# Router and expert tiles turned from two stored f16 halves instead of from fp32 rows

## The chip, the cores and the metric

The kernel runs on one core of one Trainium2 chip. The metric is the device time of one execution in microseconds. The core has TensorE (PE, with weight loads as PEld), VectorE (DVE), ScalarE (ACT), GpSimd (POOL), SyncE (SP, here only an issuer of DMAs) and 16 DMA engines.

## The reference

A graph layer and then a mixture of experts, both residual, over 12,500 rows of 256 features:

```python
def _layernorm(x, axis=-1, eps=1e-05):
    m = jnp.mean(x, axis=axis, keepdims=True)
    v = jnp.var(x, axis=axis, keepdims=True)
    return (x - m) / jnp.sqrt(v + eps)
# graph layer: agg = zeros.at[dst].set(x[src]); h = concat(x, agg) @ W.T + b
x = x + _L0_gnn_ref(_layernorm(x, axis=-1), edge_index, L0_gnn_W, L0_gnn_b)
x = x + _L0_ffn_ref(_layernorm(x, axis=-1)[None], ...)[0]
# the second one, with 8 experts and top 2, on tokens [N, 256]:
logits = tokens.astype(jnp.float32) @ router_w.astype(jnp.float32).T
probs = jax.nn.softmax(logits, axis=-1)
rw, re = jax.lax.top_k(probs, TOP_K)
rw = rw / jnp.maximum(rw.sum(-1, keepdims=True), 1e-12)
combine = jnp.zeros((N, E), tokens.dtype).at[jnp.arange(N)[:, None], re].set(rw)
out = tokens
for e in range(E):
    h = jax.nn.gelu(tokens @ w1[e] + b1[e], approximate=False)
    y = h @ w2[e] + b2[e]
    out = out + combine[:, e:e + 1] * y
```

## The kernel before, in words

The order on every engine is written out by hand; engines meet through counting semaphores, and an engine does its instructions strictly in the order of the code. There are 98 token tiles of 128 rows. Four stages follow one another.

**Edge and node stage** (to about 433 us). One-hot matmuls find the last edge of each node, and the graph layer's matmuls leave its aggregated part in the DRAM table `agg_rows`. The change doesn't touch it.

**Router stage** (about 436 to 584 us), the first stage the change touches. The 98 tiles go in 15 pieces (`PIECES`): 13 of 7 tiles, one of 4, one of 3. For each piece n, POOL gathers 7 tiles from `agg_rows` by indirect DMAs (line 504) into one of two buffers. DVE adds them to `xs` (line 1208), takes the statistics (lines 1212 and 1215), then waits for ACT's square root (line 675, `std_ready`) and makes the reciprocal and the negated mean (lines 1219 and 1220, `ln_ready`). ACT then writes the normalised rows of each tile as fp32 into `t32` (line 682, two pieces deep, `t_ready`). As soon as a tile is there, PE turns it by two fp32 transposes (line 840), ACT copies the turned tiles, two at a time, from PSUM to `tT` (line 670), and PE multiplies them with the router weights in fp32 (line 829). SP stores each piece's rows to the DRAM table `tok_rows` (line 420); a `t32` buffer may be written again once its store has landed (`rows_stored`). The table's rows hold 256 fp32 values and four more (1,040 bytes). `route` (lines 1180 to 1199) picks the top two of 28 tiles at a time on DVE: twice between pieces (after pieces 5 and 9), twice at the end (28 and 14 tiles).

**Placing** (584 to 629 us). DVE and PE give each token a slot among 125 expert tiles, one tile for one pair of experts; the list of rows `gidx` ends it. The four further values of a row go to `tok_rows` here (line 422).

**Expert stage** (629 us to the end). A loop takes 8 tiles per turn, as a software pipeline. In step j PE does the first layer of tile j (24 f16 matmuls, line 928), turns tile j+2 by two fp32 transposes (`tile_in`, line 894), and does the second layer of tile j-2 (14 matmuls of 256 columns, lines 938 and 943). The first layer takes tokens in two f16 halves: ACT rounds the turned tile to the high half (`high_tokens`, line 707) and DVE subtracts that from PSUM for the low half (`low_tokens`, line 1319). The hidden values are split in the same way (lines 712 and 1325); DVE combines the result (lines 1331, 1335 and 1338). POOL gathers the rows of tile j+8 (line 508) and scatters the finished rows (line 519).

## Time and profile before

| | |
|---|---|
| median of 3 runs | 1038.36 us (1037.43 to 1041.5) |
| the profiled execution | 1040.73 us, span 1038.7 us |
| PE, PEld busy | 885.9 us (85%), 811.9 us (78%) |
| DVE, ACT, POOL busy | 829.3 (80%), 569.0 (55%), 469.2 us (45%) |
| mean granted TensorE clock | 0.899 of 2.4 GHz |
| chain that ended last | PE 60%, DVE 25%, issue 6%, POOL 4% |
| DMA | 103.26 MB, mean 99 GB/s |

The shares are means over stages with different limits, so each stage has to be read by itself: the router stage and the expert stage have rows of their own below. A busy time of PE is modelled and is not the same as PE at its peak.

### The profile page before, as it was taken

How to read it: one execution, taken by the hardware profiler on the slowest of the kernel's cores; microseconds unless marked ns; L12 is line 12 of the kernel's file. 1: busy time of each engine (PE TensorE's matmuls, PEld its weight loads, DVE VectorE, ACT ScalarE, POOL GpSimd, SP SyncE). 2: the span in 40 equal slices, each digit the busy share in tenths (PEclk: the TensorE clock that was granted, in tenths of full speed). 3: DMA queues.
4: the chain of work that ended last, by engine and by line, in shares of the span. 5: the costliest groups of instructions: out<-in, count | busy, mean ns of one | idle time of the engine just before them, and what ended most of it. 6: DMA issues, size and time to landing. Idle time of an engine off the chain costs nothing.

```text
span 1038.7 us, 28747 instructions
## 1 busy us (share of the span) xinstructions
PE 885.9 (85%) x9598; PEld 811.9 (78%) x9599; DVE 829.3 (80%) x1801; ACT 569.0 (55%) x1565; POOL 469.2 (45%) x529
## 2 busy tenths in 40 slices
PE   0488888888887999649898746999999999999997
PEld 0477777777786899549898636999999999999996
DVE  6999999999958887656785894777777777777776
ACT  2345555555545766246556344665666656666564
POOL 9000000000037667577774003666667666676663
PEclk9889999999998999855555578999999999999999
DMA  6960000000025665456665171222222222222230
GB/s 195 301 225 21 30 20 30 20 30 20 31 85 173 202 184 161 121 152 204 201 206 176 38 7 47 79 81 78 78 78 74 77 75 82 80 76 79 79 65 12
DMA packets 78990, 103.26 MB, mean 99 GB/s; under 512 B 22505, under 2 KB 64482, under 8 KB 78938
## 3 DMA queue, kind: packets, MB, share of 16 engines
q0 software_dynamic: 21408, 54.87, 18.7%
q1 hardware_dynamic: 57530, 47.73, 16.3%
q8 instruction: 28, 0.46, 0.2%
q14 instruction: 24, 0.20, 0.1%
HBM read 62.12 MB, written 44.02 MB: 102 GB/s over the span
## 4 chain that ended last, share of the span: by engine, by line
PE 60%; DVE 25%; issue 6%; POOL 4%; DMA 2%; ACT 2%; DVEq 1%; POOLq 0%; ACTq 0%
PE bank L928 16%; PE bank L943 15%; DVE arena L1040 8%; PE bank L748 7%; PE bank L771 6%; DVE arena L1027 6%; PE bank L829 3%; POOL arena L504 3%; PE bank L894 3%; PE bank L938 3%; PE bank L783 2%; PE bank L792 2%; PE bank L840 2%; DVE big L1208 1%; DVE arena L1047 1%
## 5 line engine op out<-in xcount | busy, mean ns | idle before, releaser
L492 POOL DMA_INDIRECT arena<-key_rows,cid x98 | 93.8, 957 | 308.6 <-DVEq L1135 271.8
L943 PE MATMUL bank<-w2s,arena 128*128 x1500 | 197.8, 273 | 0.0
L928 PE MATMUL bank<-arena,w1s 128*128 128x128 f16 x3000 | 190.5, 221 | 6.3 <-issue 5.4
L928 PEld LDWEIGHTS bank<-arena,w1s 128*128 x3000 | 179.0, 98 | 13.4 <-issue 8.9
L519 POOL DMA_INDIRECT out<-arena,gidx x125 | 133.8, 1070 | 112.6 <-DVE arena L1338 95.0
L508 POOL DMA_INDIRECT arena<-tok_rows,gidx x125 | 121.8, 974 | 104.2 <-DVE gidx L1314 66.5
L943 PEld LDWEIGHTS bank<-w2s,arena 128*128 128x128 f16 x1500 | 146.5, 98 | 17.2
L748 PE MATMUL bank<-arena 125*128 125x100 bf16 x1600 | 84.0, 216 | 75.2 <-DVE arena L1040 75.2
L748 PEld LDWEIGHTS bank<-arena 125*128 125x128 bf16 x1600 | 80.2, 102 | 83.8 <-DVE arena L1040 47.3
L771 PE MATMUL bank<-wgs,arena 128*128 128x256 f16 x1176 | 144.2, 274 | 0.0
L720 ACT ACTIVATE arena<-bank,b1s 128x128 f32<-128x128 f32 x500 | 141.6, 372 | 1.5 <-PE bank L928 1.5
L707 ACT ACTIVATE arena<-bank 128x256 f16<-128x256 f32 x125 | 47.9, 383 | 159.4 <-PE bank L894 159.4
L771 PEld LDWEIGHTS bank<-wgs,arena 128*128 128x128 f16 x1176 | 115.5, 98 | 19.4
L1027 DVE TENSOR_TENSOR arena<-arena 125x4096 bf16<-125x4096 bf16 x50 | 114.3, 2287 | 1.6 <-PE bank L748 1.1
L504 POOL DMA_INDIRECT arena<-agg_rows,gat x98 | 94.6, 965 | 38.5 <-issue 28.4
L1319 DVE TENSOR_TENSOR arena<-bank,arena 128x256 f16<-128x256 f32 x125 | 53.1, 425 | 68.5 <-ACT arena L707 68.5
L1325 DVE TENSOR_TENSOR arena<-arena 128x512 f16<-128x512 f32 x125 | 87.2, 698 | 11.3 <-ACT arena L712 5.1
L829 PEld LDWEIGHTS bank<-rws,arena 128*128 128x128 f32 x392 | 90.0, 333 | 6.3 <-ACT arena L670 6.3
L1040 DVE TENSOR_TENSOR arena<-arena 125x1600 bf16<-125x1600 bf16 x100 | 92.3, 986 | 0.0
L829 PE MATMUL bank<-rws,arena 128*128 128x8 f32 x392 | 85.4, 345 | 3.4 <-ACT arena L670 3.3
L712 ACT ACTIVATE arena<-arena 128x512 f16<-128x512 f32 x125 | 77.7, 622 | 0.1
L840 PE MATMUL bank<-ident,arena 128*128 128x128 f32 x196 | 55.2, 431 | 25.1 <-ACT arena L682 25.1
(215 smaller groups left out, 1470.1 us busy)
## 6 DMA issues: line engine op xcount, KB each, us to landing
agg_rows<-arena SPq DMA_DIRECT2D x49, 256.0 KB, 2.2
tok_rows<-arena SPq DMA_DIRECT2D x13, 896.0 KB, 4.7
big<-x SPq DMA_DIRECT2D x6, 1792.0 KB, 15.0
arena<-w SPq DMA_DIRECT2D x16, 256.0 KB, 4.0
arena<-tok_rows,gidx POOLq DMA_INDIRECT x125, 2.8
out<-arena,gidx POOLq DMA_INDIRECT x125, 2.5
big<-x SPq DMA_DIRECT2D x1, 1664.0 KB
arena<-key_rows,cid POOLq DMA_INDIRECT x98
```

The lines of the kernel that those rows point to most:

```text
L492: gp.indirect_dma_start(er[:, b % 2, s, :], None, key_rows, bass.IndirectOffsetOnAxis(cid[:, t:t + 1], 0)).then_inc(er_full[b % 2], 16)
L504: gp.indirect_dma_start(pg[:, n % 2, s, :], None, agg_rows, bass.IndirectOffsetOnAxis(gat[:, t:t + 1], 0)).then_inc(pg_full[n % 2], 16)
L508: gp.indirect_dma_start(xg[:, j % DEPTH, :], None, tok_rows, bass.IndirectOffsetOnAxis(gidx[:, j:j + 1], 0)).then_inc(xg_full[j % DEPTH], 16)
L519: gp.indirect_dma_start(out, bass.IndirectOffsetOnAxis(gidx[:, j:j + 1], 0), ob[:, j % 4, :], None, bounds_check=N - 1, oob_is_err=False). ...
L720: last = sc.activation(h32[:, u % 2, at:at + P], bank[2 + u % 2][:, at:at + P], ACT.Gelu, bias=b1s[:, ds(e[x], 1), f], scale=1.0 / SCALE)
L748: last = mm(bank[4][:, h * TP:(h + 1) * TP], oh_lo[:, at, :, c % 2], oh_hi[:, at, :, c % 2], start=(c == 0), stop=(c == GC - 1))
L771: last = mm(to[:, h * D:(h + 1) * D], a[:, k, h * D + c * P:h * D + (c + 1) * P], wgs[:, w, c, half * D:(half + 1) * D], start=(not early ...
L829: last = mm(to, tT[:, m % 2, h * D + c * P:h * D + (c + 1) * P], rws[:, c, :], start=(c == 0), stop=(c == 1))
L928: last = mm(bank[2 + u % 2][:, at:at + P], parts[x, w, c, f], a[:, u % 4, c * P:(c + 1) * P], start=(n == 0), stop=(n == 5))
L943: last = mm(to, a[:, u % 4, at:at + P], parts[x, w, c], start=False, stop=(n == 5))
L1027: ve.tensor_tensor(oh_lo[:, of, :, :], iota[0:CH, :, :].unsqueeze(1).broadcast_to([CH, GC // 2, P, 2]), lo7[:, ds((2 * d + h) * GC, GC)].r ...
L1040: last = ve.tensor_tensor(oh_hi[:, :, a * H2:(a + 1) * H2, :], oh_2, oh_1[:, :, a:a + 1, :].broadcast_to([CH, GC, H2, 2]), ALU.mult)
```

## The change

The rows are kept three times over in the same buffer and table row: as 256 fp32 values (for the result), as 256 f16 values (the high half), and as 256 f16 values of the remainder (the low half). A table row grows from 1,040 to 2,064 bytes.

- Router stage: after the fp32 rows of a whole piece are written, ACT makes the high halves in one instruction (new line 690, `th_ready`), and DVE the low halves in one instruction (new line 1209, `low_rows`, `tl_ready`). `low_rows(n-1)` stands in DVE's order between the statistics of piece n and its reciprocal. PE turns a tile by four f16 transposes once the whole piece's low halves are there, ACT copies each tile's four turned quarters (512 f16 values) by itself, interleaved with the next piece's rows, and PE makes the logits with six f16 matmuls in place of two fp32 ones. The piece's store waits for `tl_ready` and is twice as large.
- The router weights are scaled by 64 and split into two f16 halves (three small DVE instructions before the first piece); the exponential takes the scale out again.
- Expert stage: PE turns the stored halves by four f16 transposes; one DVE copy of 512 f16 values takes them from PSUM (`tokens_in`), in place of ACT's rounding and DVE's subtraction. The gathers bring 2,064 bytes per row.

```diff
-ROW = D + 4
+ROW = 2 * D + 4
+TB = 4
...
-        t32 = Arena(arena, arena_bytes).take([P, 2, B, D], f32)
+        rows = Arena(arena, arena_bytes).take([P, 2, B, 2 * D], f32)
+        split = Arena(arena, arena_bytes).take([P, 2, B, 2, 2 * D], f16)[:, :, :, 1, :]
...
             for n, (first, more) in enumerate(PIECES):
-                sp.wait_ge(t_ready, first + more)
-                sp.dma_start(tok_rows[first * P:(first + more) * P, 0:D].rearrange("(s p) d -> p s d", p=P),
-                             t32[:, n % 2, 0:more, :]).then_inc(rows_stored[n % 2], 16)
+                sp.wait_ge(tl_ready, n + 1)
+                sp.dma_start(tok_rows[first * P:(first + more) * P, 0:2 * D].rearrange("(s p) d -> p s d", p=P),
+                             rows[:, n % 2, 0:more, :]).then_inc(rows_stored[n % 2], 16)
...
+            def copy_transposed(t):
+                act.wait_ge(tt_ready, t + 1)
+                if t >= TB:
+                    act.wait_ge(lg_ready, t - TB + 1)
+                sc.activation(tT[:, t % TB, :, :].rearrange("p k r -> p (k r)"), transposed(t % 2),
+                              ACT.Copy).then_inc(tt_full, 1)
...
                 if n >= 2:
                     act.wait_ge(rows_stored[n % 2], 16 * (n // 2))
+                    act.wait_ge(tt_ready, sum(PIECES[n - 2]))
                 for s in range(more):
                     t = first + s
-                    sc.activation(t32[:, n % 2, s, :], xs[:, t, :], ACT.Identity, bias=nmr[:, t:t + 1],
+                    sc.activation(rows[:, n % 2, s, 0:D], xs[:, t, :], ACT.Identity, bias=nmr[:, t:t + 1],
                                   scale=rstd[:, t:t + 1]).then_inc(t_ready, 1)
-                    if n >= 1 and s == 1:
-                        copy_transposed(m)
-                        m += 1
...
+                    if n >= 1 and s >= 1:
+                        copy_transposed(first - PIECES[n - 1][1] + s - 1)
+                act.wait_ge(t_ready, first + more)
+                sc.activation(split[:, n % 2, 0:more, 0:D], rows[:, n % 2, 0:more, 0:D], ACT.Copy).then_inc(th_ready, 1)
+                if n >= 1:
+                    for t in range(first - PIECES[n - 1][1] + more - 1, first):
+                        copy_transposed(t)
...
-            def high_tokens(i, u):
-                wait_tile(act, xd_ready, i, u, 1)
-                wait_tile(act, h_ready, i, u, -3)
-                sc.activation(xth[:, u % 4, :], bank[u % 2][:, 0:2 * P], ACT.Copy).then_inc(xth_ready, 1)
...
+            for n, (first, more) in enumerate(PIECES):
+                pe.wait_ge(tl_ready, n + 1)
+                for s in range(more):
+                    t = first + s
+                    if t >= 2:
+                        pe.wait_ge(tt_full, t - 1)
+                    for k in range(4):
+                        last = nc.tensor.transpose(bank[t % 2][:, 0:D].bitcast(f16)[:, k * P:(k + 1) * P],
+                                                   split[:, n % 2, s, k * P:(k + 1) * P], identh[:, :])
                     last.then_inc(tt_ready, 1)
+                    if t >= 1:
+                        logit(t - 1)
...
+            def low_rows(n):
+                more = PIECES[n][1]
+                dve.wait_ge(th_ready, n + 1)
+                ve.tensor_tensor(split[:, n % 2, 0:more, D:2 * D], rows[:, n % 2, 0:more, 0:D],
+                                 split[:, n % 2, 0:more, 0:D], ALU.subtract).then_inc(tl_ready, 1)
...
                 step(last)
                 dve.sem_inc(var_ready, 1)
+                if n >= 1:
+                    low_rows(n - 1)
                 dve.wait_ge(std_ready, T // 2 + n + 1)
                 step(ve.reciprocal(rstd[:, of], std[:, of]))
...
-            def low_tokens(i, u):
-                wait_tile(dve, xth_ready, i, u, 1)
+            def tokens_in(i, u):
+                wait_tile(dve, xd_ready, i, u, 1)
                 wait_tile(dve, h_ready, i, u, -3)
-                ve.tensor_tensor(xtl[:, u % 4, :], bank[u % 2][:, 0:2 * P], xth[:, u % 4, :], ALU.subtract
-                                 ).then_inc(xtl_ready, 1)
+                ve.tensor_copy(xT[:, u % TB, :, :].rearrange("p k r -> p (k r)"), bank[u % 2][:, 0:D].bitcast(f16)
+                               ).then_inc(xt_full, 1)
```

On DVE, one full piece of the router stage stands so in the program before (the add, the statistics, the reciprocal and the negated mean):

```order
L1208 TENSOR_TENSOR big<-big,arena 128x256 x7
L1212 BN_STATS bst<-big 128x6 x7
L1215 BN_AGGR mv<-bst 128x2 x7
L1219 RECIPROCAL rstd<-std 128x7
L1220 SCALAR_TENSOR_TENSOR nmr<-mv,rstd 128x7
```

And so in the changed one, for piece n, where line 1209 is `low_rows` of piece n-1:

```order
L1217 TENSOR_TENSOR big<-big,arena 128x256 x7
L1221 BN_STATS bst<-big 128x6 x7
L1224 BN_AGGR mv<-bst 128x2 x7
L1209 TENSOR_TENSOR arena<-arena 128x7x256
L1230 RECIPROCAL rstd<-std 128x7
L1231 SCALAR_TENSOR_TENSOR nmr<-mv,rstd 128x7
```

The low halves of the piece before have come between the statistics and the two instructions that ACT's next piece waits for.

On ACT, one full piece before (the root, the rows of line 682 and the copies of line 670, each copy of two tiles or of one):

```order
L675 ACTIVATE std<-mv,eps 128x7
L682 ACTIVATE arena<-big,nmr,rstd 128x256 x2
L670 ACTIVATE arena<-bank 128x256
L682 ACTIVATE arena<-big,nmr,rstd 128x256 x5
L670 ACTIVATE arena<-bank 128x512 x3
```

And in the changed program the end of one piece and the start of the next (rows are line 685, copies line 672, the high halves line 690):

```order
L672 ACTIVATE arena<-bank 128x512
L685 ACTIVATE arena<-big,nmr,rstd 128x256
L672 ACTIVATE arena<-bank 128x512
L690 ACTIVATE arena<-arena 128x7x256
L672 ACTIVATE arena<-bank 128x512
L677 ACTIVATE std<-mv,eps 128x7
L685 ACTIVATE arena<-big,nmr,rstd 128x256 x2
L672 ACTIVATE arena<-bank 128x512
```

Four copies per piece of this piece's own tiles have become seven of the piece before, the high halves stand behind the last row of the piece, and one copy and the next root stand behind them.

## Rows read from the trace of the kernel before

**Rows 1.** The page's second part: granted TensorE clock in 40 slices of the span.
```profile
PEclk9889999999998999855555578999999999999999
```

**Rows 2.** The chain of waits from 455 to 582 us, its shares by line.
```profile
by line: PE bank L829 23.1%; POOL arena L504 14.4%; PE bank L840 13.3%; issue 9.6%; DVE big L1208 6.6%; DVE bst L1212 5.0%; ACT arena L682 4.0%; DVE big L1277 2.3%; DVE big L1281 2.1%; DMA arena<-agg_rows,gat 1.8%; DVE mv L1215 1.2%; DVE bi
```

**Rows 3.** Windows: length, busy us (count) PE, PEld, DVE, ACT, POOL, clock, DMA share, GB/s.
```profile
450.00:582.00 132.00, 121.08 (x581) 117.22 (x581) 93.01 (x367) 80.53 (x170) 83.38 (x87) 0.50 0.60 185
516.05:524.59 8.54, 8.54 (x43) 8.54 (x44) 5.79 (x23) 5.68 (x13) 6.69 (x7) 0.50 0.69 210
```

**Rows 4.** Timeline of PE, router stage: start, length, line, count.
```profile
519.40 1.09 PE L840 MATMUL bank<-ident,arena 128*128 128x128 f32 x4
521.89 1.72 PE L829 MATMUL bank<-rws,arena 128*128 128x8 f32 x8
```

**Rows 5.** Timeline of DVE, one full piece; in brackets idle time before and its releaser.
```profile
518.54 2.46 DVE L1208 TENSOR_TENSOR big<-big,arena 128x256 f32<-128x256 f32 x7 [1.27 <-DMA arena<-agg_rows,gat]
521.15 2.38 DVE L1212 BATCH_NORM_STATS2 bst<-big 128x6 f32<-128x256 f32 x7
523.57 0.58 DVE L1215 BATCH_NORM_AGGREGATE mv<-bst 128x2 f32<-128x6 f32 x7
525.40 0.20 DVE L1219 RECIPROCAL rstd<-std 128x7 f32<-128x7 f32 x1 [1.26 <-ACT std L675]
```

**Rows 6.** Timeline of ACT, router stage.
```profile
525.84 1.09 ACT L682 ACTIVATE arena<-big,nmr,rstd 128x256 f32<-128x256 f32 x2 [0.47 <-DVE nmr L1220]
527.10 2.55 ACT L682 ACTIVATE arena<-big,nmr,rstd 128x256 f32<-128x256 f32 x5
575.33 0.60 ACT L670 ACTIVATE arena<-bank 128x512 f32<-128x512 f32 x1 [0.91 <-PE bank L840]
575.82 0.29 ACT L675 ACTIVATE std<-mv,eps 128x3 f32<-128x3 f32 x1
```

**Rows 7.** Timeline of DVE: statistics of piece 1; first route's start, its end; last two routes.
```profile
459.70 0.58 DVE L1215 BATCH_NORM_AGGREGATE mv<-bst 128x2 f32<-128x6 f32 x7
...
496.48 0.38 DVE L1180 TENSOR_REDUCE big<-bank 128x28 f32<-128x224 f32 x1
...
502.41 2.43 DVE L1208 TENSOR_TENSOR big<-big,arena 128x256 f32<-128x256 f32 x7
...
576.43 0.38 DVE L1180 TENSOR_REDUCE big<-bank 128x28 f32<-128x224 f32 x1
...
583.77 0.27 DVE L1180 TENSOR_REDUCE big<-bank 128x14 f32<-128x112 f32 x1 [0.60 <-PE bank L829]
```

**Rows 8.** Groups by line (busy us, mean ns): splits of 512 values, a long ACT copy.
```profile
L712 ACT ACTIVATE arena<-arena 128x512 f16<-128x512 f32 x125 | 77.7, 622 | 0.1
...
L1325 DVE TENSOR_TENSOR arena<-arena 128x512 f16<-128x512 f32 x125 | 87.2, 698 | 11.3 <-ACT arena L712 5.1
...
L698 ACT ACTIVATE big<-big,pone 128x1750 bf16<-128x1750 bf16 x7 | 12.3, 1754 | 24.3 <-DVEq L1298 24.3
```

**Rows 9.** Timeline of PE, matmuls of 16-bit data at the lower clock.
```profile
583.66 2.40 PE L853 MATMUL bank<-ones,big 128*28 128x1 bf16 x84
...
634.58 2.74 PE L928 MATMUL bank<-arena,w1s 128*128 128x128 f16 x24 [0.70 <-issue]
```

**Rows 10.** The page's sixth part: DMA issues, count, size of one, us to landing.
```profile
tok_rows<-arena SPq DMA_DIRECT2D x13, 896.0 KB, 4.7
big<-x SPq DMA_DIRECT2D x6, 1792.0 KB, 15.0
```

**Rows 11.** Expert stage: the window of one tile, columns as in rows 3.
```profile
703.52:706.61 3.09, 3.09 (x42) 2.92 (x40) 2.40 (x6) 1.84 (x7) 2.01 (x3) 1.00 0.23 68
```

**Rows 12.** Timeline of PE and POOL, expert stage.
```profile
703.52 1.50 PE L928 MATMUL bank<-arena,w1s 128*128 128x128 f16 x24
704.86 0.39 PE L894 MATMUL bank<-ident,arena 128*128 128x128 f32 x2
705.08 0.27 PE L938 MATMUL bank<-arena,ones 128*128 x1
...
703.10 1.02 POOL L519 DMA_INDIRECT out<-arena,gidx  x1 [0.78 <-DVE arena L1338]
704.42 0.97 POOL L508 DMA_INDIRECT arena<-tok_rows,gidx  x1 [0.30 <-issue]
```

**Rows 13.** The page's fifth part: two gathers of other row sizes (1,000 and 1,040 bytes).
```profile
L492 POOL DMA_INDIRECT arena<-key_rows,cid x98 | 93.8, 957 | 308.6 <-DVEq L1135 271.8
...
L508 POOL DMA_INDIRECT arena<-tok_rows,gidx x125 | 121.8, 974 | 104.2 <-DVE gidx L1314 66.5
```

98 lines of the change are left out of this document (42 added, 56 removed).

## The prediction

> **What bounds the kernel now.** I read the clock by slices first, then the windows and the chain of waits of the router stage, then the three engines' timelines in one piece, and last one tile of the expert stage.
>
> The granted clock is eight tenths and more in most slices, but 0.5 from about 450 to 582 us [rows 1, 3]: the router stage runs at 1.2 GHz, although PE is busy for 121.08 of its 132 us. In its middle a full piece takes 8.54 us and PE is busy in all of it [rows 3]; the chain names its fp32 logits and transposes most (L829 23.1%, L840 13.3%), and behind them the gathers, L504 with 14.4% [rows 2]. DVE has 5.79 and ACT 5.68 us of work in the same piece. So the stage is bound by PE, closely followed by the gathers, and the other two have about 2.8 us of room per piece. But that room is only worth what the order of the waits leaves of it: ACT needs DVE's negated mean before it writes a piece [rows 6], DVE needs ACT's root before that [rows 5].
>
> In the expert stage one tile takes 3.09 us, PE is busy in all of it at full clock, DVE for 2.40, ACT for 1.84, POOL for 2.01 us [rows 11]. Only PE counts there.
>
> **Expert stage, part by part.** PE's two fp32 transposes take the time from 704.86 to 705.08, so 0.22 us; the 24 f16 matmuls of 128 columns before them take 703.52 to 704.86, 0.056 us each [rows 12]. Four f16 transposes are 4 x 0.056 = 0.223 us. Bounds: 0.22 us less (if they cost nothing) and, at a matmul of 256 columns' 0.109 us each (half of the fp32 pair's 0.22), 0.22 us more per tile; I take the row of the same shape and type, so the change is about +0.005 us x 125 = +0.6 us. ACT's rounding goes and DVE's subtraction becomes a copy of 512 f16 values. Its cost lies between nothing and the 0.698 us of L1325, 512 values from SBUF [rows 8]; at the upper end, even without taking the old subtraction off, DVE is at 2.40 + 0.70 = 3.10 us, with it taken off well inside 3.09. PE's work hides it. POOL issues one gather and one scatter of about 1 us each and waits 0.78 us for DVE [rows 12]; gathers of 1,000 and 1,040 bytes per row take 957 and 974 ns [rows 13], so the size hardly shows, and I add nothing for 2,064 bytes. Only the first gather's landing lies open, and I give it +0.5 us. The stage gains nothing and loses about 1 us.
>
> **Router stage: the work.** PE per tile: four f16 transposes at 2.74 / 24 = 0.114 us (128 columns, lower clock), six f16 logits of 8 columns between 2.40 / 84 = 0.029 and 0.114 us [rows 9]. So 0.63 to 1.14 us in place of half of (0.89 + 1.57) = 1.23 us (starts of neighbouring groups: [rows 4] and the spacing they show). I take the upper end; a piece is then 8.0 us of PE, down from 8.5.
>
> ACT per full piece: seven rows at 0.49 (2.55 for five, the last one's tail off) [rows 6] = 3.4; seven copies of 512 values, each 0.49 from its start to the next instruction's (575.33 to 575.82) = 3.4, where there were 2.1 us of them; the high halves, 1,792 values: at L698's rate 1.754 / 1750 x 1792 = 1.80 us; at L712's 512 values in 0.622 us, taken per value, 2.18 us at most [rows 8]; a straight line through 512 and 1,750 gives 1.79. I take 1.8. With the root 8.9 us.
>
> DVE per full piece: 5.8 as before and the low halves of 1,792 values. L1208 does 7 x 256 values of the same operation as seven instructions in 2.46 [rows 5], an upper end; L1325's 0.698 for 512 plus 1,280 values at one per 1.04 to 1.09 ns (the second from L1325 against L1208's 0.42 for 256) gives 2.03 to 2.09. I take 2.05.
>
> **Router stage: the path.** No engine is full with this. What is new is a ring: ACT can't start piece n's rows before the negated mean of n; DVE makes that only behind `low_rows(n-1)`; that waits for the high halves of n-1; those stand behind all seven rows of n-1 and six copies of the piece before. Once round:
> - rows and six copies: if ACT never waits, 7 x 0.49 + 6 x 0.49 = 6.4 us. PE gives a turned tile each 1.1 us at the slow end; two are ready when ACT comes to its first copy at 1.0 us, the third follows that copy's logits, the sixth is ready 6.0 us after ACT's start and copied at 6.45. I take 6.45;
> - ACT waits for its own last row to be written out before the high halves (0.59 alone against 0.49 in sequence): 0.1;
> - high halves 1.8, low halves 2.05;
> - reciprocal, negated mean and the way back to ACT: 525.40 to 525.84 = 0.44 [rows 5, 6].
>
> Sum 10.84 us per full piece, 2.3 more than 8.54. The last copy and the next root (0.8 us) lie beside the low halves.
>
> Now the stage. Piece 1's statistics end at 460.28 [rows 7], `low_rows(0)` is ready by then, so ACT starts piece 1 at 460.28 + 2.05 + 0.5 = 462.85. Eleven rounds later it starts piece 12, at 462.85 + 119.2 = 582.1, and two of the rounds hold a route: it takes 502.41 - 496.48 = 5.93 us of DVE [rows 7], and with the next add and statistics (5.6 us, rows 5) DVE is 11.5 us behind the negated mean, when the high halves were ready at 8.35: +3.2 each, so 588.5. Piece 13 starts at 599.3. It has 4 tiles, but ACT copies piece 12's seven behind it, at PE's pace, before the root of piece 14: +8.6 us, 607.9 (7.3 with fast logits). Piece 14: three rows and two copies 2.5, high halves of 768 values 0.9, low halves 1.0: the third route starts 4.5 us later, at 612.4. Before, it starts at 576.43. It and the small work behind it take 583.77 - 0.60 - 576.43 = 6.74 us, after which the last logits, ready at about 616.5, are waited for no more: the last route starts at 619.1 in place of 583.77 [rows 7]. That is +35.4 us. From there to the list of rows nothing changes.
>
> The three DVE instructions on the router weights are short and stand where DVE then waits for the first gather; without that cover they would cost under 1 us.
>
> Sum: 1040.73 (profiled execution, its span 1038.7) + 35.4 + 0.6 + 0.5 = 1077.2 us. The median before is 2.4 us below that execution, so I predict a median of 1075 us.
>
> **Two rules beside the rows.** The clock stays at 0.5 in the router stage while PE is 92% busy [rows 1, 3]. The Trainium skill (TensorE: Matmul & The Clock Gate, "What's actually happening") says that the half rate is the default and that activity releases it. By that rule the new f16 work might find the clock at 2.4 GHz, and the trace so far speaks against its plain reading. The clock case below is worked from rows.
>
> The larger store is the open transfer. 896 KB land in 4.7 us [rows 10] beside the gathers; twice that is 9.4 us, and the ring leaves 11.3 us from a store's issue to the wait for it (10.84 and the 0.44). The Trainium skill (DMA: Bandwidth & Descriptors, "Why small descriptors are slow") says that each packet carries a fixed cost of some cycles, so rows twice as long move more than as fast per byte; by its 3 cycles beside 32-byte beats the estimate is 9.0 us in place of 9.4. No row shows 2,048-byte rows being stored.
>
> **The rivals.**
> - The store binds the ring (0.13). For: the DMA engines are 0.69 busy in a piece of 8.54 us with 210 GB/s [rows 3]; the new piece moves 2.75 MB in 10.84 us, 254 GB/s, or 0.83. 1,792 KB loads took 15.0 us [rows 10], though several were queued at once. Against: the doubled 4.7 fits. It decides from a landing of 11.3 us; at 12.5 the ring is 12.05 and eleven rounds cost 13 us more, 1088; at 15.0, 1115.
> - PE gets the full clock in the router stage (0.10). ACT then never waits for PE (6.37 for 6.45), the logits are fast at the end, and the placing's matmuls run quicker: 11 x 0.08 + 1.3 + 1 to 2 us less, about 1071.
> - Larger gathers bind the expert stage (0.04). If POOL's issue grows with the bytes, 0.97 becomes 1.94, POOL needs 1.02 + 1.94 + 0.6 = 3.56 us per tile, +0.47 x 117 tiles = +55: 1130. It decides from 1.47 us. Rows 13 speak against it.
> - The other side (0.05): the ring isn't there, since the DVE and ACT work finds room beside PE, and PE's 8.54 us become 7 x 1.14 = 8.0. It needs the waits from high halves over low halves to the next mean to lie under something, and decides where they fit into 8.5 us. For: DVE and ACT have 2.8 us of room each. Against: that room doesn't lie where the two splits stand. Ten PE-bound pieces x 0.54 = 5 us less: 1033. In between (0.02): the gathers pace it and nothing changes.
> - My forecast, the ring at 10.5 to 11.2 us: 0.66, by itself 1067 to 1083.
>
> A difference within 0.5% (5 us) can't be told from none with this kernel. Faster: 0.04. Same: 0.03. Slower: 0.93. The range leaves out the far ends of the store and of the gathers below, and the other side above: 1062 to 1094.
>
> **What would show it.** Router stage: DVE's reciprocal idle before it no more on ACT's root; `low_rows` idle before it on ACT's line 690; rows of ACT (line 685) idle for 1.5 us on the negated mean; full pieces 10.8 us apart from start to start; L690 at 1.8 and L1209 at 2.05 us; the last route near 619 us. Store: landing under 11 us, no wait of ACT on it. Expert stage: 3.09 us per tile and no wait of PE. I am wrong if the pieces come 8 to 9 us apart, if ACT waits for the store, or if a tile of the expert stage isn't 3.1 us.

## The result and the profile after

The changed kernel takes 1075.76 us (median of 8 executions, 1073.42 to 1076.92), the kernel before 1040.26 us (8 executions on the same chip, 1037.43 to 1041.5). The ratio is 1.0343, with a 95% interval of 1.0329 to 1.0357: 35.5 us slower. The profiled execution took 1076.08 us, its span 1074.0.

First the page of the changed kernel: the clock in 40 slices, the HBM total, three groups of instructions, and the store.

```profile
PEclk9789999999989999555555558999999999999999
...
HBM read 78.50 MB, written 56.86 MB: 126 GB/s over the span
...
L507 POOL DMA_INDIRECT arena<-tok_rows,gidx x125 | 122.1, 977 | 115.8 <-DVE gidx L1326 78.0
...
L1331 DVE COPY arena<-bank 128x512 f16<-128x512 f16 x125 | 53.1, 425 | 90.8 <-PE bank L893 90.8
L838 PE MATMUL bank<-identh,arena 128*128 128x128 f16 x392 | 57.7, 304 | 81.9 <-DVE arena L1209 81.9
...
tok_rows<-arena SPq DMA_DIRECT2D x13, 1792.0 KB, 7.2
```

The router stage still shows a granted clock of 0.5, now over eight slices (six in [rows 1]). The new transposes (L838) wait 81.9 us for the low halves (L1209): PE has left the path there. The gather of the expert stage takes 977 ns where it took 974 [rows 13], although its rows are twice as long.

Then the windows of the changed kernel: the stretch of the router stage, one full piece, one tile of the expert stage. Columns as in [rows 3].

```profile
450.00:582.00 132.00, 56.29 (x731) 38.82 (x732) 100.06 (x322) 96.80 (x178) 94.99 (x84) 0.50 0.68 231
496.96:507.38 10.42, 5.36 (x72) 3.69 (x71) 7.58 (x24) 8.70 (x16) 8.29 (x8) 0.50 0.78 265
703.52:706.61 3.09, 3.09 (x46) 2.93 (x43) 2.38 (x6) 1.76 (x6) 1.99 (x3) 1.00 0.32 97
```

PE falls from 121.08 to 56.29 us of the 132, and the piece is longer all the same: 10.42 us for 8.54 [rows 3]. No engine is full in it. PE works 5.36 us, DVE 7.58, ACT 8.70 of 10.42. Where nobody is full, the time is a ring of waits, and the timelines show it. ACT in this piece (the alternating rows L685 and copies L672 between 498.43 and 502.31 are left out):

```profile
496.96 1.09 ACT L685 ACTIVATE arena<-big,nmr,rstd 128x256 f32<-128x256 f32 x2 [1.73 <-DVE nmr L1231]
497.96 0.57 ACT L672 ACTIVATE arena<-bank 128x512 f16<-128x512 f16 x1
...
502.80 0.59 ACT L672 ACTIVATE arena<-bank 128x512 f16<-128x512 f16 x1
503.28 1.70 ACT L690 ACTIVATE arena<-arena 128x1792 f16<-128x1792 f32 x1
504.86 0.60 ACT L672 ACTIVATE arena<-bank 128x512 f16<-128x512 f16 x1
505.34 0.32 ACT L677 ACTIVATE std<-mv,eps 128x7 f32<-128x7 f32 x1
```

DVE at the same time:

```profile
499.42 2.39 DVE L1221 BATCH_NORM_STATS2 bst<-big 128x6 f32<-128x256 f32 x7
501.84 0.58 DVE L1224 BATCH_NORM_AGGREGATE mv<-bst 128x2 f32<-128x6 f32 x7
505.01 2.02 DVE L1209 TENSOR_TENSOR arena<-arena 128x1792 f16<-128x1792 f32 x1 [2.60 <-ACT arena L690]
506.95 0.20 DVE L1230 RECIPROCAL rstd<-std 128x7 f32<-128x7 f32 x1
507.18 0.17 DVE L1231 SCALAR_TENSOR_TENSOR nmr<-mv,rstd 128x7 f32<-128x7 f32 x1
507.88 0.39 DVE L1183 TENSOR_REDUCE big<-bank 128x28 f32<-128x224 f32 x1 [0.53 <-PE bank L827]
```

Read the starts as one chain. Rows begin at 496.96; the high halves (L690) begin at 503.28; the low halves (L1209) at 505.01, and DVE had been idle for 2.60 us waiting for ACT; the reciprocal (L1230) at 506.95 and the next rows at 507.38. DVE has nothing to wait for at the reciprocal any more, where it waited 1.26 us for ACT's root before [rows 5]. ACT in its turn is idle for 1.73 us before the rows, on DVE's negated mean.

PE in the same piece, and at the start of the next one:

```profile
500.53 0.32 PE L827 MATMUL bank<-rwh,arena 128*128 128x8 f16 x6 [0.20 <-ACT arena L672]
500.71 0.59 PE L838 MATMUL bank<-identh,arena 128*128 128x128 f16 x4
...
507.09 0.61 PE L838 MATMUL bank<-identh,arena 128*128 128x128 f16 x4 [3.32 <-DVE arena L1209]
```

PE stands idle for 3.32 us until the low halves of the piece are there. The totals of the waits between 455 and 620 us (waiter, what it waited for, us in total, times, longest) and the chain of the same stretch by line say the same for all pieces:

```profile
PE bank L838 <- DVE arena L1209: 81.9, 14, 30.2
...
DVE arena L1209 <- ACT arena L690: 30.9, 11, 4.8
...
ACT arena L685 <- DVE nmr L1231: 24.6, 14, 2.2
...
DVE big L1217 <- DMA arena<-agg_rows,gat: 5.7, 1, 5.7
...
ACT arena L672 <- PE bank L838: 1.4, 3, 0.7
```

```profile
by line: ACT arena L672 16.2%; DVE arena L1209 15.5%; ACT arena L685 12.9%; ACT arena L690 9.8%; issue 6.5%; PE bank L838 5.3%; PE bank L827 5.1%; DMA arena<-agg_rows,gat 4.6%; DVE bst L1221 4.4%; DVE big L1217 4.3%; POOL arena L503 1.9%; D
```

The chain was led by PE (23.1% and 13.3% in [rows 2]); now ACT's copies, rows and high halves and DVE's low halves make 54.4% of it, PE 10.4%. No wait of ACT on a store occurs.

The last route starts at 617.57 us, the first gather of the expert stage at 662.96. The table below places the time of all kernels that ran by four numbers of their traces: ACT's first root (the router stage's start), the start of the last route (its end), the time from the first gather of the expert stage to the end of the span, and a full piece without a disturbance (the distance of two of ACT's roots, or of ACT's first rows). From the last route to the first gather it is 45.3 to 45.4 us in every one of them. The first root comes between 448.08 and 451.84 us, although the work ahead of it is the same but for a few short instructions, so a position alone is good to some 3 us; the time from the first root to the last route is the better measure of the stage. The experiments ran on three chips, where the kernel before took 1039.5 to 1039.9 us (medians).

| kernel | median us | ratio (95%) | first root | last route | first gather to end | full piece |
|---|---|---|---|---|---|---|
| before | 1040.26 | 1 | 451.54 | 583.77 | 409.5 | 8.54 |
| after | 1075.76 | 1.0343 (1.0329 to 1.0357) | 451.08 | 617.57 | 411.0 | 10.42 |
| e_bytes | 1046.20 | 1.0057 (1.0037 to 1.0077) | 450.63 | 588.83 | 410.1 | 8.5, beside rounds with longer gather waits of 9.1 to 10.5 |
| e_low1 | 1056.49 | 1.0158 (1.0129 to 1.0188) | 451.79 | 599.45 | 410.9 | 9.17 |
| e_high1 | 1061.34 | 1.0208 (1.0188 to 1.0228) | 448.27 | 602.47 | 411.1 | 9.14 |
| e_expert32 | 1073.84 | 1.0325 (1.0299 to 1.0352) | 449.63 | 616.18 | 410.3 | as after |
| e_store2 | 1098.54 | 1.0565 (1.0544 to 1.0587) | 450.42 | 639.13 | 411.0 | 10.9 to 15.2 |
| e_turn32_free | 1072.25 | 1.0307 (1.0286 to 1.0328) | 450.40 | 611.79 | 413.6 | 10.21 |
| e_turn32_free2 | 1065.68 | 1.0248 (1.0228 to 1.0268) | 451.23 | 604.17 | 413.7 | 8.48, beside rounds of 9.1 to 9.8 |
| e_turn32_free3 | 1059.20 | 1.0194 (1.0173 to 1.0214) | 450.35 | 598.46 | 413.4 | as e_turn32_free2 |
| e_ahead | 1068.14 | 1.0276 (1.0259 to 1.0293) | 451.50 | 609.60 | 410.8 | 9.33 |
| e_fill | 1056.33 | 1.0132 (1.0068 to 1.0196) | 451.84 | 605.69 | 409.5 | 9.2 to 11.6, with the clock |
| e_fill4 | 1039.18 | 0.9984 (0.9974 to 0.9995) | 448.08 | 584.44 | 409.4 | 8.0 to 11.6, with the clock |

So of the 35.3 us that the span grew, 33.8 lie ahead of the last route and 1.5 behind the first gather. From the first root to the last route it is 166.49 us, before 132.23: 34.3 more.

### The profile page after: what moved, and what is told of

Read it like the earlier page. It is cut to its first block, busy times and chain, and to the rows that moved or that the text cites. A ratio compares the mean times of both kernels' runs of the same rounds, so it can differ in the third digit from the quotient of the medians.

```text
span 1074.0 us, 29954 instructions
## 1 busy us (share of the span) xinstructions
PE 836.3 (78%) x10240; PEld 745.0 (69%) x10241; DVE 844.2 (79%) x1819; ACT 591.3 (55%) x1497; POOL 484.9 (45%) x529
## 4 chain that ended last, share of the span: by engine, by line
PE 55%; DVE 27%; ACT 6%; issue 6%; DMA 2%; POOL 2%; DVEq 1%; POOLq 0%; ACTq 0%
PE bank L928 16%; PE bank L943 15%; DVE arena L1040 8%; PE bank L746 6%; PE bank L769 6%; DVE arena L1027 6%; PE bank L893 3%; PE bank L938 3%; ACT arena L672 2%; DVE arena L1209 2%; PE bank L781 2%; ACT arena L685 2%; PE bank L790 2%; POOL arena L503 2%; ACT arena L690 2%
## 5 line engine op out<-in xcount | busy, mean ns | idle before, releaser
L928 PEld LDWEIGHTS bank<-arena,w1s 128*128 x3000 | 178.4, 98 | 14.7 <-ACT arena L720 10.5
L503 POOL DMA_INDIRECT arena<-agg_rows,gat x98 | 108.8, 1111 | 46.8 <-issue 34.1
L1331 DVE COPY arena<-bank 128x512 f16<-128x512 f16 x125 | 53.1, 425 | 90.8 <-PE bank L893 90.8
L838 PE MATMUL bank<-identh,arena 128*128 128x128 f16 x392 | 57.7, 304 | 81.9 <-DVE arena L1209 81.9
L838 PEld LDWEIGHTS bank<-identh,arena 128*128 128x128 f16 x392 | 33.8, 128 | 83.3 <-DVE arena L1209 52.9
L1347 DVE SCALAR_TENSOR_TENSOR arena<-bank,arena 128x256 f32<-128x256 f32 x125 | 60.5, 484 | 16.9 <-PE bank L943 5.5
L685 ACT ACTIVATE arena<-big,nmr,rstd 128x256 f32<-128x256 f32 x98 | 56.4, 594 | 25.1 <-DVE nmr L1231 25.1
```

Of the source, the lines that this page charges most:

```text
L503: gp.indirect_dma_start(pg[:, n % 2, s, :], None, agg_rows, bass.IndirectOffsetOnAxis(gat[:, t:t + 1], 0)).then_inc(pg_full[n % 2], 16)
L838: last = nc.tensor.transpose(bank[t % 2][:, 0:D].bitcast(f16)[:, k * P:(k + 1) * P], split[:, n % 2, s, k * P:(k + 1) * P], identh[:, :])
L928: last = mm(bank[2 + u % 2][:, at:at + P], parts[x, w, c, f], xT[:, u % TB, 2 * a + c, :], start=(n == 0), stop=(n == 5))
```

## The experiments

The theory was the ring: rows, high halves (ACT), low halves (DVE), negated mean, next rows. The rivals were the bytes (rows of 2,064 bytes in `tok_rows`: larger stores beside the gathers, larger gathers later), the turning itself, and the clock.

### Are the splits the ring? Low halves, then high halves, of one tile only

`e_low1` makes the low halves of the first tile of a piece only, `e_high1` the high halves of the first tile only; every instruction, wait and byte of the DMAs stays, and the halves that are left out are set to zero once, ahead of the first piece (two instructions, not shown here). (Both give up the halves of the other tiles, so their expert work runs on other values.)

```diff
 # e_low1, DVE
-ve.tensor_tensor(split[:, n % 2, 0:more, D:2 * D], rows[:, n % 2, 0:more, 0:D],
-                 split[:, n % 2, 0:more, 0:D], ALU.subtract).then_inc(tl_ready, 1)
+ve.tensor_tensor(split[:, n % 2, 0:1, D:2 * D], rows[:, n % 2, 0:1, 0:D],
+                 split[:, n % 2, 0:1, 0:D], ALU.subtract).then_inc(tl_ready, 1)
 # e_high1, ACT
-sc.activation(split[:, n % 2, 0:more, 0:D], rows[:, n % 2, 0:more, 0:D], ACT.Copy).then_inc(th_ready, 1)
+sc.activation(split[:, n % 2, 0:1, 0:D], rows[:, n % 2, 0:1, 0:D], ACT.Copy).then_inc(th_ready, 1)
```

> The changed kernel, where the low halves are made for the first tile of each piece alone (the others stay zero; this part is left out). Ring theory: the low halves' 1.94 us in the round become 0.4, but the last copy and the root, 0.8 us, now come later than they, so the round goes from 10.43 to about 9.25 us: 12 to 16 us less, about 1061. Bytes theory and a theory of PE's new f16 work: no change, 1075.

> The changed kernel, where ACT makes the high halves for the first tile of each piece alone (the others stay zero; this part is left out) and DVE's low halves are whole. The mirror of the run with the low halves cut. Ring theory: 1.73 us in the round become 0.4, so it goes from 10.43 to about 9.1 us; the last copy and the root (0.8 us) still lie under the low halves' 1.94: about 17 us less, 1056 to 1061. Bytes theory: no change, 1075.

`e_low1` took 1056.49 us, 19.3 less than after; the piece 9.17 us. DVE in it:

```profile
500.19 0.42 DVE L1209 TENSOR_TENSOR arena<-arena 128x256 f16<-128x256 f32 x1 [2.02 <-ACT arena L690]
500.86 0.20 DVE L1233 RECIPROCAL rstd<-std 128x7 f32<-128x7 f32 x1 [0.25 <-ACT std L677]
```

The low halves fall from 2.02 to 0.42 us, 1.60 less, and the piece gets shorter by 1.25. Most of the rest is the new wait of the second row: with DVE this quick, ACT's root, behind the last copy, is late by 0.25 us. That is the 0.8 us of copy and root that the prediction laid beside the low halves; they are covered only while the low halves last.

`e_high1` took 1061.34 us, 14.4 less; the piece 9.14 us, 1.28 less than 10.42. Either split is thus on the ring, and shortening either one shortens every plain round. Had one engine alone set the pace, only the shortening on that engine would have shown. The totals differ from what was expected (12 to 16 us less and about 17): 19.3 and 14.4, or 18.8 and 12.3 from the first root to the last route. The rounds with a route make most of the difference. They take 12.6 to 12.7 us in `e_low1`, 14.67 in `e_high1` and 14.63 in after: with a route, DVE's own work (route, add, statistics, low halves) leads the round, the low halves are part of it and the high halves are not.

### Are the bytes enough? The kernel before with rows of 2,064 bytes

Everything of the kernel before stays (fp32 transposes, no halves), only `tok_rows` gets 516 values per row, 512 of them stored from the buffers (the upper 256 are zeros, written once ahead of the pieces) and all gathered in the expert stage.

```diff
-ROW = D + 4
+ROW = 2 * D + 4
 ...
-sp.dma_start(tok_rows[first * P:(first + more) * P, 0:D].rearrange("(s p) d -> p s d", p=P),
-             t32[:, n % 2, 0:more, :]).then_inc(rows_stored[n % 2], 16)
+sp.dma_start(tok_rows[first * P:(first + more) * P, 0:2 * D].rearrange("(s p) d -> p s d", p=P),
+             rows[:, n % 2, 0:more, :]).then_inc(rows_stored[n % 2], 16)
```

> The kernel before, with the larger rows alone: a table row has 2,064 bytes, the store of a piece takes 512 values per row (the upper 256 are zeros written once ahead of the pieces) and the gathers bring 2,064 bytes. No halves are made. Ring theory: the kernel before plus 1 to 5 us (1.2 us of the expert stage at most, and one slow gather of the start as in the changed kernel), 1041 to 1045 us. Bytes theory: most of the 35 us, 1065 to 1075.

It took 1046.20 us, 6 more than before: far from the 1065 to 1075 of the byte theory, and 1 us above the range of the ring theory. DVE's waits from 455 to 600 us in this kernel, beside them the window from 470 to 510 us:

```profile
DVE big L1214 <- DMA arena<-agg_rows,gat: 22.8, 8, 4.1
...
470.00:510.00 40.00, 36.70 (x173) 34.79 (x172) 28.43 (x110) 22.89 (x49) 28.13 (x30) 0.50 0.85 294
```

and the same two of the kernel before:

```profile
DVE big L1208 <- DMA arena<-agg_rows,gat: 15.5, 8, 2.5
...
470.00:510.00 40.00, 37.62 (x180) 36.09 (x179) 29.80 (x115) 24.31 (x51) 30.18 (x32) 0.50 0.64 196
```

The stores raise the DMA share from 0.64 to 0.85, and DVE waits 7.3 us longer for the gathers over the stage; the last route starts 5.1 us later (6.0 counted from the first root). The expert stage costs 0.6 us more. So the bytes are a real but small part: about 6 of the 35.5 us, if they cost the same beside the ring, which no run shows by itself. The changed kernel points to less: there DVE waits for a gather only once between 455 and 620 us (5.7 us, in the list of waits above), in a round 3.3 us longer than the others.

### Does a busier queue bind? Every piece stored twice

```diff
 sp.dma_start(tok_rows[...], rows[:, n % 2, 0:more, :]).then_inc(rows_stored[n % 2], 16)
+sp.dma_start(more_rows[...], rows[:, n % 2, 0:more, :]).then_inc(rows_stored[n % 2], 16)
```

(`more_rows` is a second table, and the waits on `rows_stored` count 32.)

> The changed kernel with every piece stored twice (the second time to a table that nobody reads). The store of a piece landed in 7.2 us, the round leaves 10.9. My rival on the store said that it decides from 11.3 us on. Two stores should land in about 13 to 15 us, ACT's rows then wait 2 to 4 us per piece for them, and the time goes to 1100 to 1125. If DMA traffic rather than the wait cost the time, it would go up in proportion even below that bound, to well above 1110.

It took 1098.54 us, 22.8 more than after and just under the expected range. The window from 470 to 510 us, the landing of the second stores, and ACT's waits between 465 and 620 us:

```profile
470.00:510.00 40.00, 16.07 (x210) 11.07 (x210) 26.02 (x87) 24.70 (x48) 30.34 (x28) 0.50 1.02 380
...
more_rows<-arena SPq DMA_DIRECT2D x13, 1792.0 KB, 14.2
...
ACT arena L688 <- issue: 34.8, 8, 6.5
```

The DMA engines show a share of 1.02 and 380 GB/s; here they do bind. The second store lands after 14.2 us (median), and the round of after leaves 10.9. The profile puts most of ACT's waits down to "issue", but the store is what ends them: in 11 of the 13 pieces from the third on the first row starts 0.07 us after a second store has landed; the other two are rounds with a route. After has 0.78 and 265 GB/s in its piece, so one store per piece leaves room, and two don't.

### Does the f16 turn in the expert stage matter?

The stage goes back to fp32 transposes and the two splits behind them (lines of before), the router stage stays changed, and so do the rows' bytes.

```diff
-for k in range(4):
-    last = nc.tensor.transpose(bank[u % 2][:, 0:D].bitcast(f16)[:, k * P:(k + 1) * P],
-                               xg[:, u, D:2 * D].bitcast(f16)[:, k * P:(k + 1) * P], identh[:, :])
+for c in range(2):
+    last = nc.tensor.transpose(bank[u % 2][:, c * P:(c + 1) * P], xg[:, u, c * P:(c + 1) * P], ident[:, :])
 ... high_tokens on ACT and low_tokens on DVE as before, in place of tokens_in
```

> The changed kernel, with the expert stage turned as before: fp32 transposes of the row's fp32 part, ACT's rounding and DVE's subtraction; rows of 2,064 bytes. My step on the expert stage: PE's 3.09 us per tile hold with either, the four f16 transposes cost at most 0.01 us per tile more than the two fp32 ones: 1074 to 1076 us, no change. If the new expert stage costs or gains anything of its own, the difference shows here in full.

1073.84 us, 1.9 less than after; 1.4 of it lie ahead of the last route, where the two kernels are the same and the stage is equally long from its first root (166.55 and 166.49). From the first gather to the end 410.3 us, after 411.0, before 409.5. The f16 turn costs about 0.7 us over 125 tiles, the wider gathers the other 0.8: what ACT and DVE are spared there is worth nothing, since PE's 3.09 us per tile are unchanged. The kernels that share a form of this stage agree to 0.3 us (410.8 to 411.1 us for after and the four that differ from it only ahead of it), so 0.7 is small but there.

### Can the router turn from fp32, and the halves be made beside it?

Here the router stage turns tiles in fp32, as before, and the halves are only made for the table. DVE makes the low halves of piece n-1 behind the negated mean of n, not ahead of it.

```diff
-                if n >= 1:
-                    low_rows(n - 1)
                 dve.wait_ge(std_ready, T // 2 + n + 1)
                 step(ve.reciprocal(rstd[:, of], std[:, of]))
                 ve.scalar_tensor_tensor(nmr[:, of], mv[:, of, 0], -1.0, rstd[:, of], ALU.mult, ALU.mult
                                         ).then_inc(ln_ready, 1)
+                if n >= 1:
+                    low_rows(n - 1)
...
```

(PE's turning and ACT's copies go back to the form of before, the copies now behind the high halves; not shown here.)

> The changed kernel with the router turned as before (fp32 transposes and fp32 logits, tile by tile, as soon as a row is there). Both f16 halves are still made, stored and gathered, but the low halves of a piece stand behind the next piece's negated mean on DVE, so ACT's next piece no longer waits for them. Ring theory (the wait of a piece's rows on the low halves of the piece before costs the time): a round falls back to PE's 8.5 to 9.3 us, the upper end if the later store (it now has 6.5 us to land instead of 10.9, and took 7.2) is waited for; 1042 to 1052 us. Bytes theory (the larger store and gathers cost it): as the changed kernel, about 1075. Work theory (1.7 us more on ACT and 2.0 on DVE per piece cost it wherever they stand): about 1065 or more.

1072.25 us: a plain miss. I had expected the time to be near the kernel before, and by its number alone the run fits the rival that the work costs wherever it stands. ACT and PE in one piece show why; ACT first, then PE.

```profile
495.97 1.70 ACT L695 ACTIVATE arena<-arena 128x1792 f16<-128x1792 f32 x1
497.57 1.07 ACT L675 ACTIVATE arena<-bank 128x512 f32<-128x512 f32 x2
```

```profile
495.81 1.09 PE L843 MATMUL bank<-ident,arena 128*128 128x128 f32 x4
498.21 1.88 PE L832 MATMUL bank<-rws,arena 128*128 128x8 f32 x8 [1.30 <-ACT arena L675]
```

The high halves stood between the rows and the copies of turned tiles. PE had a pair turned (495.81 + 1.09 = 496.90), but the copy came behind the 1.70 us on ACT, and PE waited for it 1.30 us. The piece takes 10.21 us. I had taken away one ring and left a second one: rows, high halves, copy, logits. `e_turn32_free2` puts the high halves ahead of the last copy of a piece, when PE has all its turned pairs but one served:

```diff
-                sc.activation(split[:, n % 2, 0:more, 0:D], rows[:, n % 2, 0:more, 0:D], ACT.Copy).then_inc(th_ready, 1)
                 while m + 1 < len(TURNED) and TURNED[m + 1][0] == n:
+                    if m + 2 >= len(TURNED) or TURNED[m + 2][0] != n:
+                        act.wait_ge(t_ready, first + more)
+                        sc.activation(split[:, n % 2, 0:more, 0:D], rows[:, n % 2, 0:more, 0:D], ACT.Copy).then_inc(th_ready, 1)
                     copy_transposed(m)
                     m += 1
```

> As the run with the router turned in fp32 and the low halves behind the mean (1072), with one more move: ACT's high halves of a piece stand ahead of the last copy of that piece, where ACT waited 2.4 us for TensorE anyway, and no longer between the rows and the first copies. In that run the low halves were out of the way, but TensorE waited 1.3 to 1.9 us per piece for ACT's copies behind the high halves, and a piece took 10.2 us. Place theory (each split costs its length exactly where it stands between two steps that wait for each other, and nothing elsewhere): a piece takes 8.5 to 9.2 us, 1044 to 1053 us, of which 6 us are the larger rows. Work theory (the added ACT and DVE work costs wherever it stands): about 1070.

1065.68 us, between the two theories and nearer to that of the work: a miss too. Undisturbed pieces do take 8.48 us (roots of ACT at 483.36 and 491.84, 515.09 and 523.57, 533.41 and 541.89, 556.05 and 564.54), as before. The others don't. One gather came 6.0 us late (a round of 14.32). The rounds with a route take 14.15, where the kernel before takes 12.2: the 2 us of low halves now stand on DVE ahead of the route. And the store, which leaves behind the low halves, is waited for in 7 of the 13 pieces from the third on. ACT and DVE in one of them:

```profile
493.23 1.09 ACT L689 ACTIVATE arena<-big,nmr,rstd 128x256 f32<-128x256 f32 x2 [1.10 <-DVE nmr L1238]
```

```profile
492.39 0.17 DVE L1238 SCALAR_TENSOR_TENSOR nmr<-mv,rstd 128x7 f32<-128x7 f32 x1
```

The mean was done at 492.56, but the rows start at 493.23. The profile names DVE for the whole wait; the store of the piece before last was issued at 486.06 and took 7.1 us, so it landed 0.07 us ahead of the rows. The same 0.07 us stand between a landing and the rows in all 7, and these rows start 0.7 to 5.3 us behind their mean, 13 us in all. The expectation of `e_turn32_free` had named this wait, and it is what the place of the splits doesn't remove: the store has one round less the low halves to land, 6.5 us, and takes 7.4. At the end of the stage the wait is longest. ACT and, behind it, DVE at that place:

```profile
593.72 1.09 ACT L689 ACTIVATE arena<-big,nmr,rstd 128x256 f32<-128x256 f32 x2 [5.66 <-DMA tok_rows<-arena]
```

```profile
596.69 0.96 DVE L1218 TENSOR_TENSOR arena<-arena 128x768 f16<-128x768 f32 x1 [7.09 <-ACT arena L698]
597.57 0.39 DVE L1192 TENSOR_REDUCE big<-bank 128x28 f32<-128x224 f32 x1
```

The third route (597.57) stood behind `low_rows` of the last piece, which waited 7.09 us for the high halves, behind ACT's 5.66 us on the store. In the kernel before it starts at 576.43 [rows 7]. `e_turn32_free3` puts that last `low_rows` behind the route:

```diff
-            low_rows(len(PIECES) - 1)
             route(2)
+            low_rows(len(PIECES) - 1)
```

> As the run at 1065.7 (router turned in fp32, low halves behind the mean, high halves ahead of the last copy), with the last piece's low halves behind the third route on DVE. In that run the rounds without a route or a transfer in the way took 8.5 us as in the kernel before, but ACT waited 5.7 us for a store at the last piece, the low halves waited 7.1 us for ACT there, and the third route behind them. Place theory: the route starts 8 us earlier, the last route is then bound by the last logits: 4 to 6 us less, about 1061. If the end isn't bound there: no change, 1066.

1059.20 us, the last route at 598.46, 5.7 us earlier: about as expected. Its span is still 18.6 us longer than that of the kernel before. 14.7 of it lie ahead of the last route: waits for stores in 7 pieces (0.6 to 4.4 us each, 11.6 us in all, 4.4 of them at the end of the stage), one late gather, the low halves ahead of two routes; these overlap in part. 3.9 us lie behind the first gather. All three kernels that turn in fp32 in the router and in f16 in the expert stage have 413.4 to 413.7 us there, where after has 411.0. Nearly all of these 2.5 us stand at one place: once per turn of the loop over 8 tiles PE is idle ahead of the first layer, with no releaser named, for 0.38 us in before, 0.49 in after and 0.67 in these three (5.4, 6.8 and 9.1 us in all). Why the turn of the loop takes longer was not found. No kernel was run that keeps the splits in these places and gives the store more room, by a third buffer or a store of the fp32 part ahead of the low halves, so how much of the loss could be had back stays open.

### The changed kernel's own work in another order

`e_ahead` has the work of after with two other orders. DVE makes the low halves of n-1 behind the negated mean of n (the edit shown above). ACT writes five rows, then alternates, then makes the high halves, the further copies, and the next piece's root ahead of the last copy:

```diff
-                    if n >= 1 and s >= 1:
-                        copy_transposed(first - PIECES[n - 1][1] + s - 1)
+                    if left and s >= 4:
+                        copy_transposed(left.pop(0))
                 act.wait_ge(t_ready, first + more)
                 sc.activation(split[:, n % 2, 0:more, 0:D], ..., ACT.Copy).then_inc(th_ready, 1)
+                while len(left) > 1:
+                    copy_transposed(left.pop(0))
+                if n + 1 < len(PIECES):
+                    root(n + 1)
+                while left:
+                    copy_transposed(left.pop(0))
...
```

(`root(n)` is ACT's root of piece n, which stood at the top of the loop; `left` is the list of the copies of the piece before.)

> The changed kernel with all its work, in another order. DVE: low halves of piece n-1 behind the negated mean of piece n. ACT: five rows first, then copies of the piece before between the other rows, the high halves, more copies, and the next root ahead of the last copy, so that the root no longer follows all of them. Ring theory: the round is no longer rows, copies, high halves, low halves, mean in a line, but ACT's own 8.9 us and the mean: 9.2 to 9.9 us, 6 to 15 us less than the changed kernel, about 1064. Bytes and work theories: no change, 1073 to 1077.

1068.14 us, 7.6 less than after, as expected (6 to 15). An undisturbed piece takes 9.33 us (roots at 484.08, 493.42, 502.74), 1.1 less. Again one round is long (14.3 us), because of a gather:

```profile
478.41 2.44 DVE L1225 TENSOR_TENSOR big<-big,arena 128x256 f32<-128x256 f32 x7 [5.98 <-DMA arena<-agg_rows,gat]
```

and the rounds with a route take 15.2 us in place of 14.6. So the order gives back what it was to give back per round and loses a part in the rare rounds and in five waits for a store (up to 1 us). With all the ring's length taken off the undisturbed pieces (8.48 in `e_turn32_free2`) or over half of it (9.33 here), making the halves in this stage was slower than not making them in every order that ran.

### The clock

The router stage of the kernel before runs at half clock with PE 92% busy [rows 3]. A rival had been that f16 work frees the clock. The two last kernels are the kernel before with two or four f16 matmuls of 512 columns, whose results nobody reads, for every pair of tiles (and PE waits once, ahead of the stage, for the weights that they read; not shown here).

```diff
                 if m >= 1:
                     logit(m - 1)
+                for c in range(2):        # e_fill4: for c in (0, 1, 0, 1)
+                    mm(bank[4 + c][:, :], identh[:, :], w1s[0][c][:, 0:2, :].rearrange("p e d -> p (e d)"),
+                       start=True, stop=True)
```

> The kernel before, with two f16 matmuls of 512 columns added behind each pair of tiles in the router stage, into two banks that are free there (their result isn't used). At the lower clock they are 2 x 0.43 us in each 2.46 us, so if the granted clock stays at 0.5 the stage gets 30 us longer (1070). If wide matmuls bring the clock to 2.4 GHz, a pair takes 1.7 us, the gathers pace the stage at 8.8 us per piece and the tail behind the last gather shrinks: 1031 to 1038. It tells whether the low clock that bounds the router stage before follows from what TensorE is given to do.

> The kernel before with four (not two) f16 matmuls of 512 columns behind each pair of tiles in the router stage; their result isn't used. With two, the granted clock came up in some stretches (0.76 from 495 to 515 us, 0.59 and 0.67 in two others) and fell back to 0.50. If four hold it at 1.0, a pair takes 1.23 + 0.86 = 2.1 us, below the 2.46 of before, and the gathers pace the stage: 1033 to 1040. If they don't, a pair takes 2.46 + 1.7 = 4.2 us and the stage gets 60 us longer: 1085 to 1100.

With two, 1056.33 us, between the two times expected, and the executions lie far apart (1047.86 to 1062.68). Two neighbouring windows of its profiled execution:

```profile
475.00:495.00 20.00, 20.00 (x88) 16.69 (x87) 10.15 (x44) 9.01 (x19) 15.27 (x16) 0.50 0.64 197
495.00:515.00 20.00, 18.39 (x113) 14.84 (x111) 15.23 (x59) 10.28 (x22) 9.50 (x10) 0.76 0.52 159
```

The first of them has PE busy for all its 20 us and shows 0.50; the second 0.76. With four, 1039.18 us, in the range expected for a clock of 1.00, and the stage shows 0.88, though not throughout; under it two of its pieces:

```profile
450.00:582.00 132.00, 124.11 (x795) 92.60 (x794) 89.47 (x347) 78.64 (x165) 81.40 (x84) 0.88 0.60 183
...
526.89:534.91 8.02, 8.02 (x60) 6.08 (x60) 5.68 (x23) 5.68 (x14) 6.15 (x7) 1.00 0.54 164
515.29:526.89 11.60, 11.60 (x62) 8.69 (x63) 5.67 (x23) 5.90 (x13) 8.85 (x10) 0.69 0.62 183
```

So the clock of this stage is not fixed: it rose when this work was added. But the added matmuls take what the clock gives. At a granted clock of 1.00 a piece takes 8.02 us, 0.5 less than before; where the clock fell, pieces took 10.1 to 11.6. From the first root to the last route it is 136.4 us, before 132.2, and the 0.16% of the whole is nothing to build on. None of the kernels that ran is usefully faster than the kernel before. In the kernel after, with f16 transposes and 8-column f16 matmuls, the clock is 0.50 in both windows of the router stage; but PE is busy for only 56.29 of the 132 us there, so no run shows what a PE full of them would be granted.

## Why the prediction was right, and where its terms were off

The forecast (1075, slower) came out at 1075.76, by the ring it named. That the ring is the cause is shown by the runs above; that the number is right to 1 us is luck, since terms of 2 to 5 us cancel. By its steps:

- **The ring.** Predicted 10.84 us per full piece, measured 10.42. By its parts, from the ACT and DVE timelines above: rows and six copies with the drain 6.32 (496.96 to 503.28; predicted 6.55); high halves 1.73 to the start of the low ones (1.8); low halves 1.94 to the reciprocal (2.05); 0.43 back to ACT (0.44). The first part held over half of the error. I had ACT wait 0.1 us for its last row to be written out before the high halves, but a copy stands between the two in the order, so that wait isn't there; and I had it wait 0.08 us for turned tiles, since I took PE's upper price.
- **PE's price.** I took 1.14 us per tile, the upper end. The four transposes take 507.09 to 507.50 and the six logits to 507.70, so 0.41 and 0.20 us, the logits 0.03 each: 0.61 in all, just under the lower bound (0.63). It was the worst single term, and it cost little because PE isn't on the ring: ACT waited for PE three times, 1.4 us in all.
- **Start of piece 1.** Predicted 462.85, measured 462.38.
- **Eleven rounds to piece 12.** Predicted 588.5, measured 588.77, by errors that cancel: 11 x 0.42 too long is -4.6 us, the route rounds took 14.63 each (4.2 more than a plain round, where I added 3.2) is +2.0, and one round of 13.73 that I had not foreseen is +3.3; with the start's -0.5 the sum is +0.2. The route rounds' excess can be read: DVE's own work leads these rounds, so the plain round's 0.42 us less don't shorten them, and DVE waits 0.53 us for the logits of the route's last tile (L1183 above), since turning now lags the pieces.
- **The round of 13.73.** POOL and DVE at its gather, in the changed kernel:

```profile
460.35 2.51 POOL L503 DMA_INDIRECT arena<-agg_rows,gat  x1 [0.30 <-issue]
...
468.01 0.76 DVE L1217 TENSOR_TENSOR big<-big,arena 128x256 f32<-128x256 f32 x2 [5.66 <-DMA arena<-agg_rows,gat]
```

  One gather's issue took 2.51 us where its neighbours take 0.95, and it landed 7.64 us after its start by the chain. Two things come together here. The long issue isn't rare: it stands in eleven rounds of this kernel (1.6 to 2.5 us), each time beside the low halves, and ends 0.81 to 0.83 us after them. One of the others, POOL and then DVE:

```profile
494.95 2.47 POOL L503 DMA_INDIRECT arena<-agg_rows,gat  x1 [0.30 <-issue]
```

```profile
494.59 2.03 DVE L1209 TENSOR_TENSOR arena<-arena 128x1792 f16<-128x1792 f32 x1 [2.60 <-ACT arena L690]
```

  In `e_low1`, with low halves of 0.42 us and stores of the same size, no gather of the stage takes longer than 1.2 us. There the gather at the same place was issued in 0.95 us and still landed 6.17 us after its start, and DVE waited 5.79 us for it, in a round of 12.25. So the long issue belongs to the low halves and costs about 1.5 us in this one round; it isn't what makes the gather late. SP issued the first store, of 1792 KB, at 462.06, in the middle of it, and at 461.14 in `e_low1`. `e_ahead` and `e_turn32_free2` show one such round each, with waits of 5.98 and 6.0 us. That the store is the cause of the late landing is an argument from the coincidence, and no run isolated it. In the later rounds the ring is longer than the gathers need, and the long issues cost nothing.
- **The end of the stage.** Predicted 30.6 us from piece 12's rows to the last route, measured 28.8: 1.0 of it by fast logits (piece 14 starts 7.62 us behind piece 13, not 8.6), 0.4 by the shorter ring. Sum for the stage +35.4 predicted, +33.8 measured.
- **Placing.** Nothing predicted, nothing found (33.78 us at the first gather).
- **Expert stage.** Predicted +1.1, measured +1.5: 0.7 for the f16 turn (0.6 predicted), 0.8 for the wider rows (0.5). The four f16 transposes take 742.24 to 742.47 = 0.23, the two fp32 ones 0.22 [rows 12], so the price per tile holds; PE's idle time at each turn of the loop, 0.49 us for 0.38, was in no term. The copy L1331 takes 425 ns, well inside its bounds and off the path. POOL's gather stayed at 977 ns.
- **The store.** Predicted 9.4 us to land, measured 7.2, and never waited for. The estimate of 9.0 from the Trainium skill (DMA: Bandwidth & Descriptors, "Why small descriptors are slow") was nearer, and still too long; that its direction is right, larger packets moving more than in proportion, the rows agree with: twice the bytes in 1.5 times the 4.7 us of [rows 10].
- **The rivals.** The store binding: no in this kernel (`e_store2` shows what it looks like when it binds), but yes in `e_turn32_free2` and `e_turn32_free3`. The full clock: no, 0.50 throughout. Larger gathers: no, 977 ns. The other side: the room of ACT and DVE was not where the splits stood; with the router turned in fp32 and the splits moved, the best kernel was at 1059.2.

What the prediction didn't see: moving the splits off the ring isn't enough to get the loss back. It worked out the room of the store for the ring alone. With the low halves moved off the ring that room shrinks to 6.5 us, the store takes 7.4, and these waits, with the route rounds and one late gather, are what keeps `e_turn32_free3`, with undisturbed pieces of 8.48 us, 14.7 us late at the last route.

## What to carry to other kernels

When a change takes work from the full engine and gives it to engines with room, write down the loop of waits that the new instructions join, and add up once round: here PE lost over half of its busy time in the stage and the piece grew by 1.9 us, because both splits stood between one piece's rows and the next piece's mean. Work that is off that loop must also be placed behind nothing that another engine waits for; the same copy of 1.70 us cost 1.7 us per piece ahead of the turned tiles and nothing ahead of the last of them, in the pieces where no store was waited for. And a move shortens what stands behind it: the low halves off the ring left the store too little time to land. Last, halves that save one f16 split per tile later are no gain where the later stage is bound by another engine: the expert stage's ACT and DVE were spared 0.08 and 0.02 us per tile, and it got no faster.
